# One stage for gates and convolution: column strips on TensorE, gates applied on the way out of PSUM, later setup moved in

## The edit

`gates` and `shifted_convolution` become one stage, `gated_convolution`, with no loops. The eight weights are loaded under `memory_lookup`; the zeroed row strips `w1s`, their nine loads and the products of w1 and w2 are gone. The sums of shifted images are taken from the image before normalization, in `memory_lookup`, beside the group matmul and the square root of `norm_vector`; one product with the reciprocal deviation is left. ScalarE fills all sixteen images, eight ahead of the gate chain and eight behind; GpSimd copies the borders in groups of four images.

Per image TensorE now computes the three branches x1, x2, x3 in PSUM: for x1 and x2 four matmuls each, of 32 weight columns into 32 PSUM partitions, every one on another shift of `pad`; for x3 one full matmul. ScalarE takes branch 0 out of PSUM with its gate as scale, VectorE adds branches 1 and 2 with theirs, TensorE multiplies by w2. Three PSUM buffers turn round. The shares, `parity`, `factor` and the memsets of `vp`, `y`, `z` and `qx` move from `soft_projections` into this stage; `wod` stays there. In VectorE's queue the order is: the product for the sums, the sum of the bias, the reciprocal of the 256 numbers (behind GpSimd's casts), `pooled`, the two share products, `parity`, the softmax of the gates in seven operations, the mixed bias, and then per step join, add and statistics of tokens; the add of bias and residual is the operation of line 607 on another PSUM buffer, and TensorE's shift of image b waits for the add of image b - 3. On TensorE the pooled sums, hidden and hat come first as before, and the bias matmul behind the shift of image 1.

```diff
+def norm_vector(dve, g, keep, beside_sums=None, beside_root=None, eps=1e-5):
...
+    if beside_sums is not None:
+        beside_sums()
...
+    if beside_root is not None:
+        beside_root()
...
+            for dst, src in zip((keep.w1t, keep.wat, keep.wbt, keep.w2t, keep.b1s, keep.bas, keep.bbs, keep.b2s), weights):
+                sp.dma_start(dst[:], src).then_inc(keep.w_in, 16)
...
+                for n, src in enumerate((image[:, :, 0, :], image[:, :, HH - 1, :], image[:, :, :, 0], image[:, :, :, WW - 1])):
+                    dve.tensor_reduce(edge[:, n // 2, n % 2, :], src, AX.X, ALU.add).then_inc(edged, 1)
+                dve.wait_ge(edged, 4)
+                dve.tensor_tensor(diff[:], edge[:, :, 0, :], edge[:, :, 1, :], ALU.subtract).then_inc(edged, 1)
...
+FLOW = 3
...
+        ps_c = [s.ps(f"cv_ps_c{i}", [P, 2, 512]) for i in range(FLOW)]
...
+        def branch(b, k):
+            return ps_c[b % FLOW][:, k // 2, k % 2 * T:(k % 2 + 1) * T]
...
+            for i in range(4):
+                own = slice(4 * i, 4 * i + 4)
+                pool.wait_ge(padded, 4 * (i + 1))
...
+                    pool.tensor_copy(dst, src).then_inc(edged, 1)
+            pool.memset(keep.vp_flat[:], 1.0).then_inc(cleared, 1)
+            pool.memset(keep.y[:].rearrange("p a b -> p (a b)"), FAR).then_inc(cleared, 1)
...
+            def scale(b):
+                act.wait_ge(shifted, b + 1)
+                if b == 0:
+                    act.wait_ge(gated, 1)
+                if b >= FLOW:
+                    act.wait_ge(projected, b - FLOW + 1)
+                act.activation(mix[:, b % FLOW, :], branch(b, 0), ACT.Copy, scale=gate[:, 0, b:b + 1]).then_inc(scaled, 1)
...
+            act.activation(warm[:, 0:1], keep.shift2[:, 0:1], ACT.Gelu)
+            fill(0)
+            fill(1)
+            act.wait_ge(hid_ps, 1)
+            act.activation(hidden[:], ps_hid, ACT.Gelu, bias=keep.bas[:, 0:1]).then_inc(hid_sb, 1)
+            act.activation(warm[:, 1:2], keep.shift2[:, 0:1], ACT.Exp)
+            act.wait_ge(soft, 3)
+            act.activation(gate[:], hat[:], ACT.Exp).then_inc(exped, 1)
+            for k in range(2):
+                act.wait_ge(shared, k + 1)
+                act.activation(keep.factor[:, T * k:T + P * k], share[:, k, P * k:T], ACT.Exp, scale=10.0).then_inc(factored, 1)
+            fill(2)
+            fill(3)
+            staggered(act, B, [(1, scale), (4, store)])
...
+            def join(b):
+                out = mix[:, b % FLOW, :]
+                dve.wait_ge(scaled, b + 1)
+                dve.scalar_tensor_tensor(out, branch(b, 1), gate[:, 1, b:b + 1], out, ALU.mult, ALU.add).then_inc(joining, 1)
+                dve.wait_ge(joining, b + 1)
+                dve.scalar_tensor_tensor(out, branch(b, 2), gate[:, 2, b:b + 1], out, ALU.mult, ALU.add).then_inc(joined, 1)
...
+            dve.wait_ge(counted_off, 2)
+            dve.reciprocal(inverse[:], place[:]).then_inc(inverted, 1)
+            dve.wait_ge(base_ready, 2)
+            dve.wait_ge(pool_ps, 1)
+            dve.tensor_scalar(pooled[:], ps_pool, bsum[:, 1:2], None, ALU.add).then_inc(pool_sb, 1)
+            dve.wait_ge(inverted, 1)
+            for k in range(2):
+                dve.tensor_scalar(share[:, k, :], inverse[:], place_of[:, k:k + 1], 1.0, ALU.mult, ALU.min).then_inc(shared, 1)
...
+            staggered(dve, B, [(1, join), (2, add), (5, count)])
...
+            def shift(b):
+                pe.wait_ge(edged, 4 * (b // 4 + 1))
+                if b >= FLOW:
+                    pe.wait_ge(added, b - FLOW + 1)
+                for k in range(2):
+                    for q in range(4):
+                        di, dj = SHIFTS[BRANCH_SHIFT[k][q]]
+                        pe.matmul(branch(b, k)[Q * q:Q * q + Q, :], keep.w1t[:, k * C + Q * q:k * C + Q * q + Q],
+                                  pad[:, b, di:di + HH, dj:dj + WW], start=True, stop=True)
+                di, dj = SHIFTS[STAY]
+                pe.matmul(branch(b, 2), keep.w1t[:, 2 * C:3 * C], pad[:, b, di:di + HH, dj:dj + WW],
+                          start=True, stop=True).then_inc(shifted, 1)
...
+            def project(b):
+                pe.wait_ge(joined, b + 1)
+                pe.matmul(branch(b, 3), keep.w2t[:], mix[:, b % FLOW, :], start=True, stop=True).then_inc(projected, 1)
...
+            staggered(pe, B, [(2, project), (0, shift), (3, turn)])
...
-            pe.wait_ge(spread, 7)
+            pe.wait_ge(spread, 3)
```

More of the change, by code:

```diff
@@ L407, with gated_convolution @@
 BRANCH_SHIFT = [[DOWN, UP, RIGHT, LEFT], [RIGHT, LEFT, DOWN, UP], [STAY] * 4]
-GATE_OF_SHIFT = [0, 0, 1, 1, 2]
 Q = 32
-def gates(nc, top, w1_rows, w1_t, b1, wa_t, ba, wb_t, bb, w2_t, b2, keep):
+FLOW = 3
+def gated_convolution(nc, top, xs_drams, keep):
     with ExitStack() as ctx:
         s = Space(nc, ctx, keep.spent)
[L416 to L452, removed]
@@ L472, in _ @@
[L472 to L485, removed]
@@ L487, in _ @@
[L487 to L536, removed]
-                dve.tensor_copy(keep.gate[rows, 0, :], gate[rows, a, :]).then_inc(soft, 1)
-                dve.tensor_copy(keep.gate[rows, 1, :], gate[rows, b, :]).then_inc(soft, 1)
-            dve.tensor_copy(keep.gate[:, 2, :], gate[:, 2, :]).then_inc(soft, 1)
-            dve.tensor_scalar(mixed[:], gate[:, 0, :], b1s[:, 0:1], None, ALU.mult).then_inc(soft, 1)
-            for k in (1, 2):
-                dve.wait_ge(soft, 15 + k)
-                dve.scalar_tensor_tensor(mixed[:], gate[:, k, :], b1s[:, k:k + 1], mixed[:], ALU.mult, ALU.add).then_inc(soft, 1)
-            dve.wait_ge(bias_ps, 1)
-            dve.tensor_scalar(keep.zbias[:], ps_bias[:, 0:B], b2s[:, 0:1], None, ALU.add).then_inc(soft, 1)
@@ L659, in turn @@
                 last.then_inc(turned, 1)
-            lagged(pe, B, 2, [(5, turn), (3, shift), (1, join)])
+            pe.wait_ge(keep.w_in, 16 * 8)
+            pe.wait_ge(summed, 1)
+            for q in range(4):
+                for k in range(3):
+                    last = pe.matmul(ps_pool[Q * q:Q * q + Q, :], keep.w1t[:, k * C + Q * q:k * C + Q * q + Q],
+                                     sums[:, BRANCH_SHIFT[k][q], :], start=(k == 0), stop=(k == 2))
+            last.then_inc(pool_ps, 1)
@@ L664 @@
+            pe.wait_ge(pool_sb, 1)
+            pe.matmul(ps_hid, keep.wat[:], pooled[:], start=True, stop=True).then_inc(hid_ps, 1)
+            pe.wait_ge(hid_sb, 1)
+            for k in range(3):
+                last = pe.matmul(ps_hat[:, k * B:(k + 1) * B], keep.wbt[:, k * C:(k + 1) * C], hidden[:], start=True, stop=True)
+            last.then_inc(hat_ps, 1)
+            staggered(pe, B, [(2, project), (0, shift), (3, turn)])
 class TokenNorm:
@@ L833, in _ @@
             act.wait_ge(norm_of.ready, 1)
-            act.wait_ge(halved, 1)
             lagged(act, NT, 2, [(8, unpack), (5, exp), (0, norm)])
-            for k in range(2):
-                act.wait_ge(share_ready, k + 1)
-                act.activation(keep.factor[:, T * k:T + P * k], share[:, P:] if k else steps, ACT.Exp, scale=10.0).then_inc(factor_ready, 1)
         @block.vector
```

333 lines of the change are left out of this document (162 added, 171 removed).

## The program it belongs to

```python
# layer 0: nearest row of a memory, added under a threshold; group norms around it
# layer 1 (xp: normed image, channels last; o = 3 * 128 outputs)
y  = einsum('bwhc,oc->bwho', xp, w1) + b1
x1 = spatial_shift1(y[..., :c])       # four quarters of the channels: down, up, right, left
x2 = spatial_shift2(y[..., c:2*c])    # the quarters the other way round: right, left, down, up
x3 = y[..., 2*c:]
a   = sum(x1 + x2 + x3, axis=(1, 2))
hat = gelu(a @ wa.T + ba) @ wb.T + bb
g   = softmax(hat.reshape(-1, 3, c), axis=1)
out = g[:, 0] * x1 + g[:, 1] * x2 + g[:, 2] * x3
z   = einsum('bwhc,oc->bwho', out, w2) + b2     # added to the image
# layer 2: token norm, q/k/v = softmax over groups of 16 of x @ [wq, wk, wv],
#          a run-length recurrence over diagonals, softmax with position shares, heads, residual
```

## Where the time went without the edit

| | |
|---|---|
| median of 3 runs | 1365.76 us (1334.64, 1365.76, 1370.62) |
| profiled execution | 1337.24 us |
| its span | 1335.5 us |
| mean granted TensorE clock | 0.888 of full speed |
| TensorE / VectorE / ScalarE / GpSimd busy | 80 / 62 / 50 / 45% of the span |

### One profiled run, no edit

One profiled execution on the slowest core, in us unless ns is written; L12 is line 12 of the kernel. 1 busy time (PEld: TensorE's weight loads), 2 busy tenths in 40 slices (PEclk: granted clock), 3 DMA queues, 4 the chain that ended last, 5 costly groups with the idle time before them and its releaser, 6 DMA issues. The chain is left out here.

```text
span 1335.5 us, 32899 instructions
## 1 busy us (share of the span) xinstructions
PE 1062.4 (80%) x9995; PEld 892.1 (67%) x9995; DVE 833.1 (62%) x2814; ACT 671.9 (50%) x1479; POOL 594.6 (45%) x990
## 2 busy tenths in 40 slices
PE   4538958899897775775999999658999986299992
PEld 3427835677776664443999999535666664299991
DVE  6574489655777736555555555556556664577875
ACT  3332358686565535432666666324556552166651
POOL 4510054223434424655344444322346666668770
PEclk9658979999999976987999999868899995599995
DMA  2112000000000008312211111224000000122216
GB/s 75 42 36 49 0 10 20 18 14 18 6 10 1 2 3 332 120 36 72 53 49 47 47 47 42 68 63 167 2 10 20 23 19 31 62 75 70 68 50 195
DMA packets 69589, 69.24 MB, mean 52 GB/s; under 512 B 17664, under 2 KB 62208, under 8 KB 68064
## 3 DMA queue, kind: packets, MB, share of 16 engines
q1 hardware_dynamic: 59264, 45.77, 11.3%
q0 software_dynamic: 10208, 21.99, 5.0%
HBM read 43.11 MB, written 24.60 MB: 51 GB/s over the span
## 5 line engine op out<-in xcount | busy, mean ns | idle before, releaser
L1539 POOL DMA_INDIRECT ys_scratch<-m_rows,m_goal x79 | 88.8, 1125 | 118.5 <-DVE m_rows L1647 112.8
L1598 ACT ACTIVATE m_w_up<-m_up 128x512 f32 x150 | 94.5, 630 | 53.7 <-PE c_ps_s L1575 28.0
L1379 POOL TENSOR_TENSOR a_z<-a_y,a_peak 128x16 f32<-128x16 f32 (+31 forms) x64 | 67.6, 1057 | 109.8 <-DVE a_peak L1290 82.2
L2542 DVE TENSOR_REDUCE c_peak<-c_ps_s 128x2 f32<-128x256 f32 (+1 forms) x128 | 65.4, 553 | 74.3 <-PE c_ps_s L2834 73.4
L2376 POOL TENSOR_SCALAR_AFFINE_SELECT c_e<-c_e 128x256 f32<-128x256 f32 x128 | 49.2, 408 | 119.3 <-ACT c_e L2457 119.2
L1601 ACT ACTIVATE m_w_down<-m_down 128x512 f32 x150 | 93.2, 621 | 16.3 <-PE c_ps_q L1585 7.4
L2457 ACT ACTIVATE c_e<-c_ps_e 128x768 f32<-128x768 f32 x64 | 51.9, 810 | 78.1 <-PE c_ps_e L2859 77.8
L1283 DVE SCALAR_TENSOR_TENSOR a_y<-a_y,a_ps_row 128x1 f32<-128x1 f32 (+51 forms) x256 | 72.5, 283 | 24.4 <-PE a_ps_row L1127 18.0
L1607 ACT ACTIVATE m_rows<-m_ps_u 128x512 f32<-128x512 f32 x79 | 47.2, 597 | 79.6 <-PE m_ps_l L1575 43.9
L2014 POOL DMA_INDIRECT xs_scratch<-m_rows,m_slot x64 | 63.2, 987 | 48.5 <-DVE m_slot L1903 31.4
L1575 PE MATMUL m_ps_u<-m_ext,m_w_up 128*128 128x128 f32 x632 | 84.7, 278 | 0.0
(11 more groups left out here) (471 smaller groups left out, 3102.9 us busy)
## 6 DMA issues: line engine op xcount, KB each, us to landing
m_rows<-xs_scratch SPq DMA_DIRECT2D x79, 64.5 KB, 1.8
m_xin<-xs_scratch SPq DMA_DIRECT2D x71, 64.5 KB
m_up<-in_m_gate SPq DMA_DIRECT2D x2, 2048.0 KB
m_up<-in_m_up SPq DMA_DIRECT2D x2, 2048.0 KB
m_down<-in_m_down SPq DMA_DIRECT2D x2, 2048.0 KB
m_y<-ys_scratch SPq DMA_DIRECT2D x16, 256.0 KB, 4.6
c_rows<-ys_scratch SPq DMA_DIRECT2D x10, 256.0 KB
xc<-in_x SPq DMA_DIRECT2D x4, 512.0 KB, 6.8
```

Of the source, the lines that this page charges most:

```text
L1379: pool.tensor_tensor(z[:, g % ZR, :, 0:wide], y[:, at:at + GROUP, 1:wide + 1], peak[:, g % 2, :, None].to_broadcast([P, GROUP, wide]), ALU ...
L1539: pool.indirect_dma_start(ys_dram, bass.IndirectOffsetOnAxis(goal[:, u:u + 1].bitcast(U32), 0), yout[:, u, :], None).then_inc(stored[u], 16)
L1598: act.activation(w_up[0][:, u % 2, :], m.up[0][:, e, :], ACT.Copy).then_inc(placed[0], 1)
L2542: dve.tensor_reduce(peak[:, b % 2, tile, half, pair[0]:pair[1] + 1, HD], ps_s[:, :, 0:P] if tile == 0 else ps_s[:, :, P:SPAN], AX.X, ALU.m ...
```

## A guess before measuring

It took the gates as a chain of short steps, the images as bound by TensorE, the projections' setup by VectorE and memsets. Images -30.5, clock +1.5, setup -6.4 took 1337.24 to 1302 us; own bounds 1290 to 1311, range 1289 to 1335.

## On the chip

The kernel now needs 2.7% less time.

The changed kernel takes 1304.24 us (median of ten runs, 1299.62 to 1309.3) against 1343.04 us for the kernel before (ten runs): a ratio of 0.9726, 95% interval 0.9691 to 0.9761, so it is faster by some 39 us. Some runs of the kernel before are disturbed and longer, and the ratio counts undisturbed runs alone; two of the three shown ahead of the prediction lay 31 and 36 us above the third, hence the other median there. The profiled execution takes 1299.99 us with a span of 1298.3, 37.2 us less than before.

A forecast was written before the change was run, and what follows sets the result against it.

The forecast's parts named there:

- start to first projection: Gates' front, from ScalarE's start at 85.25 us through fills, scale and joins to the first projection at 99.8 us.
- fourteen steps and the clock: Image steps 2 to 15 on TensorE at 2.25 us, 31.5 us, plus 1.5 us for the clock, bounds 0 and 5.
- last image: The last image running alone from scale through joins, projection and store to statistics: 4.2 us, ending at 135.5 us.
- setup of the projections: Ahead of the projection pipeline: first projection matmul at 171.9 us on the old time axis against 178.33, -6.4 us.
- everything behind: The program behind the projections' setup: the prediction's sum had no term for it.
- The lookup's end: End of the memory lookup: edge sums and small operations add 1.65 us; moved weight loads 0 to 2 us more otherwise.
- ScalarE's queue as the limit of the start: Start of gates and images: ScalarE's fills are late, so it can scale image 0 only at 98.2 us.
- The step: Steady image step on TensorE: strips 1.05, full shift 0.43, projection 0.43, transposes 0.22, form changes 0.12; 2.25 us.
- the way out of PSUM: Rival in the image steps: PSUM exits or three buffers decide, step 2.9 us, 1311 us; shares 0.17 with two others.
- The rival of strips in a row: Rival at each image's shift: strips run one behind another, +2.4 us a step, +34 in all, 1336 us; chance 0.05.
- The clock's 1.5 us: Image steps on TensorE: the clock needs some microseconds of work to come back, +1.5 us, bounds 0 and 5.
- GpSimd's memsets at nothing: Memsets moved into the gates and images stage, running beside VectorE's joins, cost nothing.

The follow-up runs named there:

- all strips on one: All eight strip matmuls of an image put on the first 32 columns of the array, against the changed kernel: 1341.72 us.
- Moving the fills: ScalarE's second eight fills put behind the scalings of the first eight images, factor exponentials behind the loop, against the changed kernel: 1298.23 us, ratio 0.9689 to before.
- a ring of two: Two PSUM buffers in place of three, against the changed kernel: two runs of 1324.12 and 1350.76 us.
- full matmuls: Each of an image's eight strip matmuls made a full matmul of 128 columns, against the changed kernel: ratio 0.9957 to the kernel before.
- the two experiments: Changed kernel with only the memsets, then only the reciprocal, share products, parity and factor, returned to the projections' stage: 1303.06 and 1301.59 us.
- memsets back: Only the memsets returned to the stage of the projections, against the changed kernel: 1303.06 us.
- shares back: Reciprocal, share products, parity and factor exponentials returned to the projections' stage, without the memsets, against the changed kernel: 1301.59 us.
- order exchanged: Loops over branches and strips exchanged, so successive strip matmuls write the same 32 columns, against the changed kernel: 1299.64 us.
- unaltered again: The changed kernel run and profiled a second time with nothing altered: 1300.63 us, ratio 0.9734 to the kernel before.

## Afterwards

### Why the prediction was right, and where not

The forecast was 1302 us, the median is 1304.24, and the profiled execution 1299.99 against a sum made for it. But the sum is closer than its terms. In the table the four rows from the start of the stage to the last image add up, as measured, to 55.09 us, where the kernel before took 82.40 (83.58 to 165.98); predicted were 53.4.

| term, us | predicted | measured in the profile |
|---|---|---|
| start of the stage | +1.65 | +3.36 (83.58 to 86.94) |
| start to first projection | 14.55 | 13.99 |
| fourteen steps and the clock | 31.5 + 1.5 | 33.42 |
| last image | 4.2 | 4.32 |
| setup of the projections | -6.4 | -7.16 |
| everything behind | 0 | -2.7 |
| sum | -35.4 | -37.2 |

**The lookup's end is the step that missed.** The change's own part was over-estimated: from the group matmul to the shift are 3.01 us instead of 1.85, +1.16 where I had 1.65 (four edge sums +1.04, the operations beside the root +0.13), and the stage's start follows 0.33 us sooner. The rest I had bounded at 0 to 2 us for weight loads, and the group matmul came 2.53 us later.

0.75 of that is there at the first norm (18.23 against 17.48 us): VectorE's first statistics wait for the input's load until 6.18 us instead of 5.43. With the changed lookup the first norm starts anywhere from 17.52 to 18.34 us in twelve profiles, so this is no mark of the change. The other 1.78 us lie between the first norm and the group matmul: 65.23 us against 63.45. In the twelve profiles that stretch takes 63.33 to 66.03 us, in three of them no more than 63.47, with the weight loads under it. Stops like that of the earlier trace rows fall at other places in each. The stretch takes 63.3 to 64.0 us where VectorE's last long one ends before 72 us, as in the kernel before, and 65.2 us or more where one more ends at about 74, as in the second of these two:

```profile
62.89 0.76 DVE L378 MAX8 best<-ps_sim 128x8 f32<-128x256 f32 x2 [3.49 <-remote]
81.01 1.71 DVE L407 TENSOR_REDUCE edge<-xc 128x16 f32<-128x256 f32 x4
```
```profile
73.70 0.77 DVE L378 MAX8 best<-ps_sim 128x8 f32<-128x256 f32 x2 [3.86 <-remote]
83.32 1.71 DVE L407 TENSOR_REDUCE edge<-xc 128x16 f32<-128x256 f32 x4
```

(all strips on one, and the changed kernel.) The first edge sum starts at 81.01 to 84.00 us in the twelve. So the loads need not cost anything, and why the stops move stays open. One profile of before could not tell which place in that spread it showed.

**ScalarE's queue as the limit of the start was right.** The first scaling was forecast 12.95 us behind the start and came at 12.45. Moving the fills brought it forward by 2.3 us and the first projection by 1.0, and what was late next was TensorE at its lower clock.

**The step was right in its sum and in its bound.** 2.25 was forecast, 2.285 measured: 1.205 for eight strips with changes of form, where I had 1.05 + 0.12. The two parts may each be off: if the changes cost the 0.315 us estimated above, 0.89 is left for the strips, 0.445 for four. TensorE has no idle in a step and VectorE 0.49 us, so the way out of PSUM did not decide. The Trainium skill's "TensorEngine Tiling (Array Packing)", Performance Considerations, says that it can become the bound after tiling; here it did not. With a ring of two the same chain gives 3.79 us a step, so that rival was one buffer away. The rival of strips in a row had its price right, +34 us for the images: with full matmuls the stage is 33.7 us longer.

**The clock's 1.5 us was right in size by luck.** I charged it to the rise; the rise cost nothing that shows, as in both profiles of the kernel the first projection comes 13.99 us behind the start, whether the second shift ran at the higher clock or not. The cost is the clock's fall behind the idle ahead of the first projection. From there to the second projection are 3.73 us, 1.45 over a step. In the second profile the clock stays, the two are 2.17 us apart and the stage lasts 50.16 us. So the term is 0 or 1.5 by run.

**GpSimd's memsets at nothing was right** in the new place: the joins are as long under them as behind them, and without the memsets the stage lasts 51.75 us instead of 51.73. The setup's gain was 0.8 us under-estimated: the two experiments show that it comes from memsets and shares together, which the prediction had priced as one wait.

**Nothing behind** was not right to the microsecond. Counted from the first projection matmul, the -2.7 us are +0.3 up to the attention's first score matmul, +3.0 in the attention, -2.6 from there to the last token-norm aggregate of line 680 (672 after the change), and -3.4 up to the end. The code of the two stretches in the middle is the same, and they vary: the attention lasts 258.1 us before, 261.1 after and 255.1 to 261.2 in the ten experiments other than the ring of two; the stretch behind it 369.6, 367.0 and 371.3 to 382.2. The last stretch is another matter: 462.4 us before, and 457.9 to 460.3 in all twelve profiles with the changed stages. Part of this may belong to the change, in a way that no run shows.

### To carry to other kernels

Price a stage by what its bounding engine has to do per iteration, and then look at the iterations before the steady state: here the start, with fills, a gate chain and a cold clock, still had some 3 us in it after the change (a stage of 50.16 us against 47.00). Setup work that crosses GpSimd and VectorE in SBUF should be taken apart or moved under operations that read PSUM. Where an unchanged stretch of a program varies by 3 us from profile to profile, a sum made against one profile is no better than that, however well its terms are known.

### What the runs showed of the hardware that was not expected

- Strip matmuls on the same 32 columns in succession cost next to nothing as long as the others have their share (2.30 against 2.285 us a step); eight on one strip cost 0.446 us each.
- The granted clock fell from 1.00 to 0.50 as an idle of 1.89 us ended (changed kernel), and 0.6 us behind the end of an idle of 1.61 us (memsets back: the projection behind it still takes 0.72 us, the strips 1.93). It stayed at 1.00 behind idles of 1.56 us (shares back), 0.99 (order exchanged) and 0.64 (unaltered again). What tells 1.56 from 1.61 no run here shows.
- A reciprocal of 128x256 elements on VectorE takes 1.75 us with or without memsets beside it, while two products of the same shape go from 0.62 to 3.86.
